# A Mamba block with a mixture of experts: where the router's softmax and the row scaling are computed

### What is the reference?

```python
rms = jnp.sqrt(jnp.mean(xf * xf, axis=-1, keepdims=True) + EPS)
xn = xf / rms * norm_weight
logits = xn @ router_weight.T + router_bias
probs = jax.nn.softmax(logits, axis=-1)
_, idx = jax.lax.top_k(logits.T, top_k)
xe = xn[idx]
...
gates = jnp.take_along_axis(probs.T, idx, axis=1)
...
contrib = (y * gates[:, :, None]).reshape(-1, d)
output = jnp.zeros((n_tokens, d), dtype=x.dtype).at[flat_idx].add(contrib)
gate_sums = jnp.zeros((n_tokens, 1), dtype=x.dtype).at[flat_idx].add(gates.reshape(-1, 1))
assigned = gate_sums > 0
output = jnp.where(assigned, output / jnp.where(assigned, gate_sums, 1.0), output)
```

### Which lines change?

In the scan phase the softmax goes, and so does the second scaling of the rows: the normalized row x1 is written straight into the table's tile, the scale of the row (1/rms) stands beside it in a 257th column, the router's matrix product is done on unscaled rows, and VectorE multiplies its result by the scale as it adds the bias, in four instructions instead of one. The table in HBM has 257 columns instead of 272. The four tables of places are set anew. In the second phase TensorE turns the logits and ScalarE copies them during the search; after the first expert's list VectorE and ScalarE make the exponentials, the sums over the chosen experts and the shares of all tokens, which go to HBM and are gathered by the list, 16 numbers for a row (before: one number, the reciprocal of the sum, and the probability from the table). Each expert's gathered rows are scaled on VectorE (8 instructions of 128 x 256) before TensorE turns them. The diff, cut to its core:

```diff
@@ -15,16 +15,15 @@
 
 
 
-PE_AT = dict(x=(0.0, 0.3, 0.3, 0.6), c=1.6, dt=(1.6, 2.0, 2.3, 3.0), under=(1.0, 1.3), y=(2.6, 3.0, 3.6, 4.3),
-             out=(4.3, 5.3, 5.6, 5.6), u=(6.0, 6.0, 6.0, 6.3, 6.6, 7.0, 7.0, 7.3), conv=(7.6, 8.0, 8.3, 8.6, 8.6,
-             9.0, 9.3, 9.6, 10.0, 10.3, 10.6, 10.6, 11.0, 11.0, 11.3, 11.6), xn=(12.0, 12.0), route=12.3,
-             logits=14.6, z=(12.6, 12.6, 13.0, 13.0, 13.3, 13.6, 14.0, 14.3), skip=(14.6, 14.6))
-ACT_AT = dict(sum=(0.6, 1.0), x=1.0, c=1.6, dt=(1.8, 2.3, 2.6, 3.3), exp=(3.0, 3.3, 4.6, 5.6), ln=5.8, halo=0.8,
-              u=(6.3, 6.6, 7.0, 7.6), conv=(9.6, 10.3, 11.3, 11.8), silu=12.6, x1=(6.8, 6.8, 7.3, 9.0), row=(7.6,
-              9.6, 10.6, 11.0), xn=(12.0, 12.3), z=(12.8, 13.3, 13.8, 14.6), skip=(14.6, 14.8), exps=13.8,
-              logits=15.8, probs=15.3)
-DVE_AT = dict(gate=(2.6, 3.3, 4.0, 4.0), add=(5.6, 6.0), norm=6.0, logits=12.6, probs=14.0)
-POOL_AT = dict(dt=(10, 10, 11, 12, 13, 15), root=8)
+PE_AT = dict(x=(0.0, 0.3, 0.3, 0.6), c=2.0, dt=(1.6, 2.3, 2.6, 3.3), under=(1.0, 1.3), y=(2.0, 3.0, 3.6, 3.6),
+             out=(4.3, 4.6, 5.0, 5.3), u=(6.0, 6.0, 6.0, 6.3, 6.6, 6.6, 7.3, 8.6), conv=(7.0, 7.6, 7.6, 8.3, 9.0,
+             9.3, 9.3, 9.6, 10.0, 10.3, 10.6, 10.6, 11.0, 11.3, 11.6, 12.0), xn=(11.3, 12.3), route=12.6,
+             logits=15.6, z=(13.0, 13.0, 13.0, 13.3, 13.6, 14.0, 14.6, 15.0), skip=(14.3, 15.3))
+ACT_AT = dict(sum=(0.6, 0.6), x=0.6, c=2.0, dt=(1.8, 2.6, 2.8, 3.3), exp=(2.0, 2.6, 3.3, 4.3), ln=5.6, halo=1.8,
+              u=(6.3, 6.3, 6.8, 9.0), conv=(8.6, 10.6, 11.0, 12.0), silu=12.8, x1=(6.3, 6.8, 7.6, 10.8), xn=(12.3,
+              12.3), z=(13.6, 13.8, 14.0, 15.0), skip=(14.6, 15.3), logits=15.8)
+DVE_AT = dict(gate=(2.3, 3.0, 3.6, 3.6), add=(5.3, 5.3), norm=5.6, logits=13.0)
+POOL_AT = dict(dt=(9, 11, 11, 12, 15, 15), root=7)
 
 
...
                 x1_made.wait_ge(sp, c)
-                sp.dma_start(chunk_rows(d["x1"], c), xk[:]).then_inc(stored.sem, 16)
+                sp.dma_start(chunk_rows(d["x1"], c), row[:, :, 0:D]).then_inc(stored.sem, 16)
+                sp.dma_start(chunk_rows(d["table"], c), row[:]).then_inc(stored.sem, 16)
                 lt_copied.wait_ge(sp, c)
                 sp.dma_start(d["logits"].rearrange("e (c q p) -> c q e p", q=Q, p=P)[c.value()],
                              lgT[:]).then_inc(stored.sem, 16)
-                probs_made.wait_ge(sp, c)
-                sp.dma_start(chunk_rows(d["table"], c), row[:]).then_inc(stored.sem, 16)
 
             load_xT(first, 0)
...
             def turn_xn(c, k):
-                out = bank("xn", c, k, [(xn_made, c, None)])
+                out = bank("xn", c, k, [(x1_made, c, None)])
                 for q in range(Q):
...
                 root_ops.wait_ge(act, c)
-                act.activation(xk[:, q, :], xk[:, q, :], ACT.Identity, scale=scales[:, 0, q:q + 1],
+                act.activation(row[:, q, 0:D], xk[:, q, :], ACT.Identity, scale=scales[:, q:q + 1],
                                bias=shift[:, q:q + 1]).then_inc(x1_made.sem, 1)
-
-            def make_row(c, q):
-                x1_made.wait_ge(act, c, q)
-                act.activation(row[:, q, 0:D], xk[:, q, :], ACT.Copy, scale=scales[:, 1, q:q + 1]).then_inc(xn_made.sem, 1)
 
             def copy_xnT(c, k):
                 t_made.wait_ge(act, c, k)
                 act.activation(xnT[:, k, :], front("xn", k), ACT.Copy, scale=nw_col[:, k:k + 1]).then_inc(t_copied.sem, 1)
-
-            def exp_logits(c):
-                sm_ops.wait_ge(act, c, 0)
-                for q in range(Q):
-                    op = act.activation(lg_e[:, q, :], lg[:, q, :], ACT.Exp, bias=lg_max[:, q:q + 1])
-                op.then_inc(ex_made.sem, 1)
-
-            def make_probs(c):
-                sm_ops.wait_ge(act, c, 2)
-                for q in range(Q):
-                    op = act.activation(row[:, q, D:], lg_e[:, q, :], ACT.Copy, scale=lg_r[:, q:q + 1])
...
                 l_made.wait_ge(dve, c)
-                dve.tensor_tensor(lg, front("route")[:, 0:Q * E].rearrange("p (q e) -> p q e", q=Q),
-                                  rb_row[:].unsqueeze(1).to_broadcast([P, Q, E]), ALU.add).then_inc(l_read.sem, 1)
-                l_read.wait_ge(dve, c)
-                dve.tensor_reduce(lg_max[:], lg, AX.X, ALU.max, negate=True).then_inc(sm_ops.sem, 1)
-
-            def softmax(c):
-                ex_made.wait_ge(dve, c)
-                dve.tensor_reduce(lg_s[:], lg_e[:], AX.X, ALU.add).then_inc(sm_ops.sem, 1)
-                sm_ops.wait_ge(dve, c, 1)
-                dve.reciprocal(lg_r[:], lg_s[:]).then_inc(sm_ops.sem, 1)
+                for q in range(Q):
+                    op = dve.scalar_tensor_tensor(lg[:, q, :], front("route")[:, q * E:(q + 1) * E], row[:, q, D:D + 1],
+                                                  rb_row[:], ALU.mult, ALU.add)
+                op.then_inc(l_read.sem, 1)
 
...
                 root_ops.wait_ge(pool, c, 6)
-                pool.tensor_tensor(scales[:, 1, :], var_e[:, 1, :], neg_half[:], ALU.pow).then_inc(root_ops.sem, 1)
+                pool.tensor_tensor(row[:, :, D], var_e[:, 1, :], neg_half[:], ALU.pow).then_inc(root_ops.sem, 1)
 
...
                     pe.wait_ge(tk_in, 80)
+                    for b in range(NB):
+                        t = pe.transpose(lgt_ps[:, b, :], lg[:, b * P:(b + 1) * P], ident[:])
+                        if b % 4 == 3:
+                            t.then_inc(lgt_made, 1)
                     with pe.Fori(0, 32) as r:
                         wait(pe, counted, Count(r, 1, 1))
...
                             t.then_inc(cut_made, 1)
+
+
+                @block.scalar
+                def _(act):
+                    flat = odds[:].rearrange("p b e j -> p b (e j)")
+                    for k in range(NB // 4):
+                        act.wait_ge(lgt_made, k + 1)
+                        act.activation(flat[:, 4 * k:4 * k + 4], lgt_ps[:, 4 * k:4 * k + 4, :],
+                                       ACT.Copy).then_inc(lgt_copied, 1)
 
 
...
                 load(Count(None, 0, 1), 1)
-                sp.wait_ge(inv_copied, 1)
-                sp.dma_start(d["inv"].rearrange("(b p) o -> b (p o)", p=P)[Q:, :], inv_rows[:]).then_inc(inv_stored, 16)
-                sp.dma_start(d["inv"].rearrange("(b p) o -> b (p o)", p=P)[:Q, :], inv_rows[0:Q, :]).then_inc(inv_stored, 16)
+                sp.wait_ge(share_ops, 5)
+                sp.dma_start(d["gates"][CH:].rearrange("(j b p) e -> p j b e", p=P, b=NB),
+                             shares[:]).then_inc(shares_stored, 16)
+                sp.dma_start(d["gates"][0:CH].rearrange("(q p) e -> p q e", p=P), shares[:, 0, 0:Q]).then_inc(shares_stored, 16)
 
...
                 def turn(e, par, turns):
-                    if turns[0] == 0:
-                        wait(pe, gathered, (e + 1) * (16 * KT))
                     for n in turns:
                         hf, k = divmod(n, KD)
+                        if k == 0:
+                            wait(pe, rows_scaled, e * HALVES + (hf + 1))
                         if e.per or e.base or n >= 2:
                             wait(pe, turn_copied, e * TURNS + (n - 1))
                         for q in range(HT):
...
                 turn(first, 0, range(TURNS))
-                pe.wait_ge(inv_ops, 4)
-                pe.transpose(inv_ps, inv[:], ident[:]).then_inc(inv_turned, 1)
 
...
                 act.wait_ge(ex_in, 16 * NC2)
+                act.wait_ge(odds_ops, 2)
+                act.activation(odds[:], odds[:], ACT.Exp).then_inc(odds_ops, 1)
                 copy_turn(first, 0, range(TURNS))
-                act.wait_ge(inv_turned, 1)
-                act.activation(inv_rows[:], inv_ps, ACT.Copy).then_inc(inv_copied, 1)
 
...
 
+                def part_logits():
+
+                    by_token = odds[:].rearrange("p b e j -> p b j e")
+                    dve.wait_ge(lgt_copied, NB // 4)
+                    dve.tensor_reduce(lg_top[:], by_token, AX.X, ALU.max).then_inc(odds_ops, 1)
+                    dve.wait_ge(odds_ops, 1)
+                    dve.tensor_tensor(odds[:], odds[:], lg_top[:].unsqueeze(2).to_broadcast([P, NB, E, J]),
+                                      ALU.subtract).then_inc(odds_ops, 1)
+
                 def sum_gates():
 
-                    dve.wait_ge(probs_in, 16)
-                    dve.scalar_tensor_tensor(taken[:], slot_hi[:].rearrange("p b (e j) -> p j b e", e=E), 0.0,
-                                             probs[:].rearrange("p (j b) e -> p j b e", j=J), ALU.is_gt,
-                                             ALU.mult).then_inc(inv_ops, 1)
-                    dve.wait_ge(inv_ops, 1)
-                    dve.tensor_reduce(total[:], taken[:].rearrange("p j b e -> p (j b) e"), AX.X,
-                                      ALU.add).then_inc(inv_ops, 1)
-                    dve.wait_ge(inv_ops, 2)
```

(107 more changed lines are left out.)

### Where does the old version spend its time?

The page is one execution under the profiler, slowest core; times in us unless marked ns, Lnnn a source line. Parts: engine busy times, 40 slices in busy tenths (PEclk is TensorE's granted clock), DMA queues, the critical chain, the costliest instruction groups (busy, mean ns, idle before and its releaser), DMA issues. The chain is left out here.

```text
span 5050.4 us, 78864 instructions
## 1 busy us (share of the span) xinstructions
PE 4431.1 (88%) x24734; PEld 2656.0 (53%) x24734; DVE 3935.7 (78%) x4983; ACT 3420.4 (68%) x5548; POOL 3802.7 (75%) x1388
## 2 busy tenths in 40 slices
PE   7999999999999999999999999999961599999990
PEld 3555555555555555555555555555541366666660
DVE  3899999989999998999999989989969434433325
ACT  4888888888888888888888888888850133232225
POOL 2888888888888888888888888888840277776753
PEclk9999999999999999999999999999985799999995
DMA  1111111221111111121111111121120133333327
GB/s 59 52 60 52 52 60 52 64 65 60 52 60 52 60 52 52 64 73 53 53 58 52 61 52 61 62 66 52 60 58 0 55 82 79 70 74 72 72 55 270
DMA packets 148372, 322.41 MB, mean 64 GB/s; under 512 B 36776, under 2 KB 109676, under 8 KB 127132
## 3 DMA queue, kind: packets, MB, share of 16 engines
q1 hardware_dynamic: 114716, 266.34, 16.0%
q0 software_dynamic: 28672, 34.69, 4.1%
q10 hardware_dynamic: 4608, 16.78, 0.8%
HBM read 246.28 MB, written 71.47 MB: 63 GB/s over the span
## 5 line engine op out<-in xcount | busy, mean ns | idle before, releaser
L962 POOL TENSOR_TENSOR sb_h<-sb_dtu,sb_b_row 128x2048 f32<-128x2048 f32 x512 | 2319.6, 4543 | 526.0 <-PE hT_ps L430 439.0
L817 DVE TENSOR_TENSOR_SCAN sb_h<-da_ps,sb_state,sb_h 128x512 f32<-128x512 f32 x1536 | 1896.9, 1267 | 41.8 <-ACT da_ps L650 36.8
L650 ACT ACTIVATE da_ps<-sb_dt,sb_a_neg 128x512 f32<-128x512 f32 x2050 | 1416.3, 692 | 308.8 <-DVE sb_h L817 294.8
L430 PEld LDWEIGHTS hT_ps<-sb_ident,sb_h 128*128 128x128 f32 x8208 | 930.1, 142 | 958.1 <-issue 599.2
L430 PE MATMUL hT_ps<-sb_ident,sb_h 128*128 128x128 f32 x8208 | 1222.8, 281 | 86.8 <-ACT sb_chT L660 36.6
L833 DVE SCALAR_TENSOR_TENSOR sb_yT<-hT_ps,sb_cT,sb_yT 128x512 f32<-128x512 f32 x1026 | 753.6, 734 | 207.8 <-PE hT_ps L430 194.7
L660 ACT ACTIVATE sb_chT<-hT_ps,sb_cT 128x512 f32<-128x512 f32 x1026 | 702.8, 685 | 192.5 <-PE hT_ps L430 185.1
L817 DVE TENSOR_TENSOR_SCAN sb_h<-da_ps,sb_h 128x512 f32<-128x512 f32 x512 | 604.0, 1208 | 54.5 <-ACT da_ps L650 45.5
L440 PE MATMUL sum_ps<-sb_chT,sb_ident 64*64 64x512 f32 x4104 | 588.5, 643 | 62.5 <-ACT sb_chT L660 58.3
L364 PE MATMUL f_ps<-sb_u,sb_conv_d 128*128 128x512 f32 x1088 | 536.3, 593 | 0.0
L1562 POOL DMA_INDIRECT rows_x<-sb_give,sb_idx x128 | 414.8, 3240 | 71.0 <-issue 41.6
(11 more groups left out here) (172 smaller groups left out, 5301.4 us busy)
## 6 DMA issues: line engine op xcount, KB each, us to landing
sb_b_row<-b_rows SPq DMA_DIRECT2D x130, 1024.0 KB, 4.7
sb_w<-in_W SPq DMA_DIRECT2D x32, 1024.0 KB, 7.0
rows_table<-sb_row SPq DMA_DIRECT2D x33, 544.0 KB
sb_xT<-in_xT SPq DMA_DIRECT2D x34, 512.0 KB, 4.4
sb_xk<-in_x SPq DMA_DIRECT2D x33, 512.0 KB, 4.3
rows_x<-sb_xk SPq DMA_DIRECT2D x33, 512.0 KB
sb_x_f<-rows_x SPq DMA_DIRECT2D x32, 512.0 KB, 4.9
out<-sb_out_f ACTq DMA_DIRECT2D x32, 512.0 KB, 5.0
```

Source lines behind the costliest of these rows:

```text
L430: t = pe.transpose(hT_ps[:, 0 if q in ON_ACT else 1, m * P:(m + 1) * P], h[:, slot, m, q * P:(q + 1) * P], ident[:])
L650: act.activation(da_ps[:, m % 2, :], dt[:, slot, m, :], ACT.Exp, scale=a_neg[:, m, n:n + 1]).then_inc(decayed.sem, 1)
L817: dve.tensor_tensor_scan(h[:, n % 4, m, :], da_ps[:, m % 2, :], h[:, n % 4, m, :], before, ALU.mult, ALU.add).then_inc(scanned.sem, 1)
L962: pool.tensor_tensor(h[:, n % 4], dtu[:, slot], b_row[:, n // GN % 2, n % GN, :].unsqueeze(1).to_broadcast([P, M, CH]), ALU.mult).then_inc ...
```

### How fast was the old version?

| | before |
|---|---|
| device time, median of 3 (range) | 5056.04 us (5038.15 to 5057.52) |
| device time of the profiled execution | 5052.23 us |
| its span | 5050.4 us |
| VectorE, ScalarE, TensorE busy from 600 to 1800 us (in the scan phase) | 1108.02, 1006.85, 1112.26 us of 1200 |
| TensorE, VectorE busy from 4110 to 4900 us (experts) | 789.80, 282.03 us of 790 |
| a scan of a tile, VectorE (L817, with a carried state) | 1267 ns |
| a SiLU over a chunk, ScalarE (L598, L608) | 1912, 1896 ns |
| a table load, ScalarE | 1283 ns |
| bias and max of the logits, sum and reciprocal, VectorE (L859, L862, L866, L868) | 213, 220, 193, 178 ns |
| statistics of 256 columns, VectorE (L851) | 407 ns |
| load of the probabilities, 16384 pieces of 64 B, issue to landing | 14.8 us |

### Faster or slower?

Change in run time: -1.5%.

| | before | after |
|---|---|---|
| device time, median of 4 | 5048.51 us | 4970.44 us |
| range | 5038.15 to 5057.52 us | 4966.94 to 4974.54 us |
| ratio, 95% interval | | 0.985 (0.9827 to 0.9873) |
| device time of the profiled execution; span | 5052.23; 5050.4 us | 4969.35; 4967.5 us |

A forecast was written before the change was run, and what follows sets the result against it. The prediction took VectorE to bound the scan phase. It summed 5056 - 48 (chunks) - 5 (tail) + 3 (transposes) + 12 (experts' scaling) = 5018 us, leaned lower to 5012 us for smaller waits, range 4940 to 5065.

The forecast's parts named there:

- VectorE bounds the scan phase, and the order counts more than ScalarE's relief: Scan phase: VectorE busy 1108 of 1200 us; little of ScalarE's 3.8 us a chunk on the path; new order counts.
- Of VectorE's wait of 4.02 us in step 12 some 3 us come back as a wait for decays: Step 12: two SiLUs with two table loads hold ScalarE 6.4 us, so some 3 of 4.02 us return.
- The scan phase gains 1 to 2 us a chunk, 48 us over 32 chunks: Scan phase: router's product moved behind the turn VectorE needs; 1 to 2 us a chunk, 48 us over 32.
- The output product's place behind the gate: Scan phase: the output product stands further behind the gate; named as part of the new order, without a size.
- the 118 of the prediction: Scan phase: a chunk taken as some 118 us, with VectorE about 9 us idle in each.
- VectorE gains nothing of its own by the changed small instructions: VectorE, scan phase: four small instructions replace 0.8 us of small ones, so it gains nothing.
- The tail 5 us shorter, the search 3 us later: After the last chunk: the softmax's tail goes, 5 us; transposes ahead of the search add 3 us.
- The scaling of the gathered rows costs 12 us over 15 experts: Later experts: four scalings of about 0.25 us between rows' landing and TensorE's turn, 0.8 us each, 12 us for 15.
- The store of the shares fits behind the first expert's product: First expert: the shares' store, about 15 us by the old load, fits behind its product.
- Slower by unlucky places: Copies and products meet 1.5 us worse a chunk, scaling costs 1.3 us an expert: 5124 us; chance of slower 0.13.

### Why was the prediction right in direction and too small?

The prediction was 5012 us, 44 less than the 5056 us of the kernel before that it started from; measured were 4970.44 against 5048.51 us, 78 less.

**The main cause.** The kernel became faster mostly by its new order of work in the scan phase, and little by the work it dropped. With the new places alone, and the softmax and the second row scaling still in, it took 4981.6 us against 5045.05 for the kernel before, on the same chip: 63 us, where the whole change gave 78. With the work dropped and the old places kept it took 5073.36 us, 28 more than before. In each chunk of the scan phase the new places shorten VectorE's waits at two spots; it waits there for blocks that TensorE turns (transposes) and for decays that ScalarE makes. The first is steps 2 to 7, which fall by 1.40 us a chunk. TensorE waited there for the gated tiles (from 600 to 3600 us of the kernel before):

```profile
PE f_ps L459 <- DVE sb_sz L839: 39.8, 26, 1.6
```

With the gate made earlier than the output product needs it, this wait of 1.53 us is gone. VectorE's idle time in these steps falls from 2.0 to 0.8 us: its waits for decays (0.55) and for the turned block (0.21) in step 2 and for the turned block in step 4 (0.79) give way to smaller ones. The new places of steps 0 to 5 alone, in the kernel before, bring 1.20 of the 1.40 us; which single place brings how much was not tried. The second spot is steps 12 and 13: the router's product stands behind the turn that VectorE waits for. With those two places put back the kernel took 5060.9 us, all of it lost in steps 12 and 13 (20.05 us instead of 17.06).

**The clock's part.** In the kernel before, TensorE's wait of 2.25 us in step 12 and the thin router's product behind it were followed in every chunk by a fall of the granted clock from 2.4 to 1.2 GHz; TensorE's sum that came next took up to 1.99 us instead of 1.09. In one such step, the sum and the turn behind it, which takes 0.66 us in the changed kernel:

```profile
1893.08 1.98 PE L440 MATMUL sum_ps<-sb_chT,sb_ident 64*64 64x512 f32 x8
...
1894.99 1.11 PE L430 MATMUL hT_ps<-sb_ident,sb_h 128*128 128x128 f32 x4
```

The trace's clock records give, from 220 to 3600 us, 139.9 us at 1.2 GHz in 37 falls (30 of them in step 12) for the kernel before and 23.9 us in 7 falls (none in step 12) for the changed one; with the work dropped and the old places it was 228.7 us, with the new places of the early steps alone 215.0 us. That is how gains elsewhere were lost again: the early places by themselves saved 1.20 us in steps 2 to 7 and lost 0.98 in steps 12 and 13, which they do not touch, and the loss stands only in the chunks in which the clock fell earlier (19.3 us and more, against 17.7 to 17.8). The Trainium skill (TensorE: Matmul & The Clock Gate, "HAM oscillation — how this bites in real kernels") describes a kernel in which a recurring wait sends the array to half rate each time, so that every next tile starts slow. The trace of the kernel before shows the same pattern, 1.98 us against 1.09, though TensorE waits here for ScalarE's copies and in the page's kernel for a DMA. The changed kernel still has TensorE waiting in step 13, 1.29 and 1.18 us, and the sum there takes 1.09 us. Why a fall begins earlier and lasts longer in some kernels than in others behind the same wait of 2.24 us is open.

**Point by point.**
- VectorE bounds the scan phase, and the order counts more than ScalarE's relief: right. On the new places the dropped work gave 0.60 us of the 2.70 us a chunk, and 0.36 of that is VectorE's own work in step 14. At most the other 0.24 us can be due to the 3.8 us a chunk taken from ScalarE.
- Of VectorE's wait of 4.02 us in step 12 some 3 us come back as a wait for decays: right, and more than said. The wait in step 13 is 3.85 us a chunk (0.72 before), since two table loads and two SiLUs hold ScalarE. The table load takes 1.28 us in the rows; the Trainium skill (ScalarE: Activation LUTs, "What ACT_TABLE_LOAD costs") gives 1283 ns for the load itself and agrees. The 1380 ns that the page adds for every switch do not show here: in the changed kernel the first SiLU starts 1.29 us after its table load does.
- The scan phase gains 1 to 2 us a chunk, 48 us over 32 chunks: this is the step that failed. It measured 2.70 us a chunk, and the end of the 32 chunks came 90.3 us earlier. The reading stopped at the largest wait of a chunk, in step 12, and what it counted there was nearly right: 4.02 us less some 3 us, and steps 12 and 13 gave 0.83. The other new places were put at nothing. The output product's place behind the gate was named and given no number, though TensorE's waits for the gated tiles were 39.8 us from 600 to 3600 us; steps 2 to 7 brought 1.40 us a chunk, and steps 11, 14 and 15 another 0.92. And the lower clock of step 12, which the row with the stretched sum would have shown, was not read at all. A chunk takes 113.2 us, not the 118 of the prediction, which changes little.
- VectorE gains nothing of its own by the changed small instructions: nearly so by their durations, 0.64 us in a chunk for 0.80, but not by where they stand. The sum and the reciprocal (0.19 and 0.18 us) stood on VectorE's path in step 14, which is 0.37 us shorter without them, some 12 us over 32 chunks; the four new instructions stand in step 13, where VectorE waits 3.85 us for decays anyway.
- The tail 5 us shorter, the search 3 us later: the two together gave 3.7 us where 2 were said. The search's first pass began 94.4 us earlier and its next one 94.0, so the transposes cost about 0.4 us and the tail gave about 4.
- The scaling of the gathered rows costs 12 us over 15 experts, 0.8 us for four scalings of 0.25: too low, and four times 0.25 is 1.0 already. TensorE's waits for it are 15.7 us, and from the first expert's second product to the last matmul the kernel lost 17.9; a scaling takes 342 ns (median), not 250, and 2 us have no row that I can name.
- The store of the shares fits behind the first expert's product: right, but with next to nothing to spare: the two stores landed in 13.5 and 14.9 us, and behind them and the gathers the gates were copied just as VectorE came to the first bias. Not foreseen: the list of the second expert no longer waits for gates, and TensorE's stall of 5.8 us ahead of it is gone.

Slower by unlucky places did not come, but it was no idle rival: moving the router's product in the kernel before, with the gate's projections and the bias of the logits behind it, made it 5255.97 us.

### What carries over to other kernels?

When three engines are busy over 80%, the largest wait is not the sum of the waits: take the length of every step of the loop from the trace, and give each moved piece a number before adding up. A wait of TensorE can cost again behind its end, if the rows there are stretched by the clock; look at the durations after a wait as well as at the wait. Work taken off an engine can be worth nothing until the places are set for it, and one mended spot may be paid for at another, so test the old work in the new order and the new work in the old.

### What was not expected of the hardware?

Changes in steps 0 to 5 alone altered how long the clock stayed at 1.2 GHz behind an unchanged wait in step 12: 215.0 us in all from 220 to 3600 us against 139.9, and 19.30 to 19.46 us for steps 12 and 13 in 19 of 28 chunks against 17.88 on average in the kernel before. Twelve extra turns on TensorE in the wait itself (0.71 us of waiting left of 2.25) kept the clock up in only 8 of 28 chunks.
